# BitLinear feed-forward in a two-layer gated cross-attention kernel: shorter scale arithmetic, weights rounded by GpSimd, limited by VectorE and narrowed by ScalarE, gated bias in the residual

## The chip, the core and the metric

One core of a Trainium2 chip runs the whole program. The metric is the device time of one launch in microseconds (us). The names of the engines in the profile are PE (TensorE matmul), PEld (TensorE weight load), DVE (VectorE), ACT (ScalarE), POOL (GpSimd) and SP (SyncE, which issues all DMAs here).

## What is computed

`x` is 8 blocks of 128 tokens by 256 features. Four sublayers follow one another, each `x = x + tanh(g) * sublayer(layernorm(x))`: a cross attention over 16 heads (layer 0), a BitLinear feed-forward, a chunked causal attention over the context, and a mixture of 8 experts. The change touches the second one:

```python
def _act_quant(x):
    scale = 127.0 / jnp.clip(jnp.max(jnp.abs(x), axis=-1, keepdims=True), EPS, None)
    return jnp.clip(jnp.round(x * scale), -128.0, 127.0) / scale

def _weight_quant(w):
    scale = 1.0 / jnp.clip(jnp.mean(jnp.abs(w)), EPS, None)
    return jnp.clip(jnp.round(w * scale), -1.0, 1.0) / scale

def _bitlinear(x, w, b):          # through _ste: the quantised values are used
    return jnp.einsum('bsd,hd->bsh', _act_quant(x), _weight_quant(w)) + b

h = gelu(_bitlinear(x, w1, b1))   # 256 -> 1024
y = _bitlinear(h, w2, b2)         # 1024 -> 256
```

Both weight matrices have 262,144 elements, held as 128 partitions x 2048. The largest magnitudes are taken per token, the weight scale over the whole matrix.

## The kernel before

The program is written by hand for each engine: every engine has one list of instructions in fixed order, and semaphores (`S[...]`) hold an instruction until its operands are there. Nothing is reordered, so whatever stands behind a waiting instruction waits too. `NB` = 8 blocks; block numbers count from 0.

**Stage 1, layer-0 attention (about 20 to 160 us).** DVE, PE, ACT and POOL run a pipeline over the iterations `i` of 16 steps `k` (on PE and ACT 8 steps `u`). For each block DVE takes 16 row maxima out of PSUM (`row_max`, L761) until `i` = 9; PE writes scores for them into a ring of three PSUM banks (L1121), so it can be at most three ahead of DVE. In the same steps PE computes the scores of an earlier block again (L1153), ACT takes the exponential (`exps`, L548), and PE multiplies by the values (`weigh_values`, L1182). PE may again be at most three banks ahead of ACT. Per block ACT then copies the result out of PSUM (`evac_oz`, L570), PE sums (`swap_sums`, L1199), DVE takes a reciprocal (`recip_sums`, L777), and POOL gates, scales and adds to the residual `xs` (`attn_out`, L433 to L440). DVE then computes the mean and variance (`stats_x0`), POOL the reciprocal root (`rstd_of`, L395 and L396), and DVE quantises the block for the feed-forward (`quantise_x`: L744 normalise, L817 maximum, `scales` L805 to L808, L821 rounding). Rounding is the addition of `ROUND` = 12582912.0 in float32; what reads the result subtracts it.

In that stage DVE also quantises the weights, in three passes each (`quantise_weights`): scale and upper limit, lower limit and rounding, removal of `ROUND` with narrowing to bf16. Those of `w1` lie in `i` = 9 at `k` = 4, 8 and 12, those of `w2` in `i` = 10 at `k` = 7, 8 and 9. The first full quantisation of a block, Q0, follows at (10, 11); Q1 is at (10, 12), Q2 to Q4 at (11, 3) to (11, 5), Q5 at (11, 10), Q6 at (11, 14), all on DVE.

**Stage 2, feed-forward (about 161 to 210 us).** DVE's iteration `i` has `hidden(i-1)` (L892: PSUM times scale plus `b1`), `ffn_out(i-5)` (L905: PSUM times scale plus `b2` into `y_ffn`), statistics (`stats_x1`), and `hidden_scales(i-2)` (L898 maximum, L805 to L808). Between them ACT does the Gelu (L617) and POOL the rounding (`round_hidden`, L466); PE turns the rounded block (`turn_h`, L1260), ACT narrows it (`evac_h`, L623), PE multiplies it (`down`, L1272). For blocks 0 to 4 POOL applies the gate and adds to `xs` (`add_ffn`, L490 and L491), for 5 to 7 DVE (L913). The last iterations already contain the start of stage 3.

**Stage 3, causal attention (about 200 to 280 us), and stage 4, experts (to the end).** In stage 3 DVE subtracts row maxima (`less_max`, L940 and L941), ACT exponentiates, PE turns and multiplies, in a loop over the blocks. The expert weights are loaded by SP into the space of `w1f` and `w2f` once both quantised copies exist; stage 4 reads them from about 279 us on.

## Time and profile before

| | |
|---|---|
| median of three runs | 361.11 us (358.82 to 361.33) |
| the profiled execution's own time | 358.89 us |
| its span, first to last instruction | 357.1 us |
| busy: PE / DVE / ACT / POOL | 282.1 / 290.3 / 189.2 / 120.6 us |
| shares of the chain that ended last: PE / DVE / issue / DMA | 36% / 35% / 10% / 7% |

The chain is followed back from the last instruction; its shares say which engines set the end. Times of day below are microseconds from the start of the span. A row of the order of time gives start, duration, engine, line, operation, output and inputs, how many in a row were merged, and in brackets the idle time before it with what ended it. Durations of two rows can overlap a little, since one instruction starts while the one before still drains.

### The profile page before, as it was taken

The page shows a single profiled execution, that of the slowest core. Times are in us where ns is not written, and L with a number is a line of the kernel's source. Part 1 is how long each engine was busy: PE and PEld are TensorE (multiplying, and loading weights), DVE is VectorE, ACT ScalarE, POOL GpSimd, SP SyncE. Part 2 cuts the span into 40 slices and gives each one's busy share as a digit, 9 for nine tenths or more (in the row PEclk, how much of TensorE's full clock was granted, in tenths as well). Part 3 has the DMA queues.
Part 4 walks back from the last instruction along what each step waited for, and adds up shares of the span by engine and source line. Part 5 has one row for each costly group of instructions (what it writes and reads, how often), then busy time and mean ns, then how long its engine had stood idle before and what let it go on. Part 6 is the DMA issues. An engine that isn't in the chain of part 4 may idle for free.

```text
span 357.1 us, 6095 instructions
## 1 busy us (share of the span) xinstructions
PE 282.1 (79%) x2072; PEld 140.4 (39%) x2082; DVE 290.3 (81%) x598; ACT 189.2 (53%) x331; POOL 120.6 (34%) x184
## 2 busy tenths in 40 slices
PE   2459687886787799884776678888898889999994
PEld 1212342333233333331455344455556534444441
DVE  2489778886879999998999597888886497888885
ACT  3401377866878769763454346667666153333332
POOL 2580413357273556655279631223211000000000
PEclk9999999899999999998899889999999999999998
DMA  5697683746755000700000300000000000000000
GB/s 151 192 311 228 171 261 100 237 140 196 235 169 141 5 4 6 237 0 0 3 0 3 117 1 0 2 3 0 2 0 2 2 1 1 15 15 25 22 15 29
DMA packets 34950, 27.14 MB, mean 76 GB/s; under 512 B 3000, under 2 KB 34248, under 8 KB 34664
## 3 DMA queue, kind: packets, MB, share of 16 engines
q1 hardware_dynamic: 34920, 26.75, 24.7%
q8 instruction: 17, 0.28, 0.3%
q14 instruction: 13, 0.11, 0.1%
HBM read 19.27 MB, written 8.20 MB: 77 GB/s over the span
## 4 chain that ended last, share of the span: by engine, by line
PE 36%; DVE 35%; issue 10%; DMA 7%; ACT 5%; SPq 4%; POOL 2%; ACTq 0%; DVEq 0%; POOLq 0%
PE PS L1386 13%; DVE m L761 6%; DMA maxima<-mrows 4%; DVE m L940 3%; PE PS L1121 3%; DVE qst L941 3%; PE PS L1153 3%; PE PS L1304 3%; DVE recip_z L777 2%; PE PS L1182 2%; PE PS L1333 2%; PE PS L1429 2%; DVE amax L898 2%; DVE wide L892 2%; SPq L268 2%
## 5 line engine op out<-in xcount | busy, mean ns | idle before, releaser
L761 DVE TENSOR_REDUCE m<-PS 128x2 f32<-128x512 f32 x128 | 79.9, 680 | 15.5 <-PE PS L1121 15.1
L548 ACT ACTIVATE wide<-PS 128x512 f32<-128x512 f32 x128 | 68.6, 594 | 27.4 <-PE PS L1153 27.1
L1121 PE MATMUL PS<-kst,qst 64*128 64x256 bf16 x256 | 48.8, 311 | 7.0 <-DMA kst<-qk_rows 4.8
L1153 PE MATMUL PS<-qst,kst 64*128 64x256 bf16 x256 | 41.6, 281 | 13.4 <-DVE m L761 6.5
L1182 PE MATMUL PS<-wide,vz 128*32 128x256 f32 x512 | 41.7, 398 | 1.9 <-ACT ozs L570 1.6
L713 ACT ACTIVATE hr<-hr 128x512 f32<-128x512 f32 x32 | 20.2, 630 | 40.1 <-DVE hr L1006 40.1
L1386 PE MATMUL PS<-w1f,xt 128*128 128x512 f32 x64 | 32.8, 594 | 0.0
L1386 PE MATMUL PS<-w2f,xt 128*128 128x512 f32 x64 | 32.7, 592 | 0.0
L1153 PEld LDWEIGHTS PS<-qst,kst 64*128 64x128 bf16 x256 | 16.4, 96 | 40.4 <-ACT wide L548 19.5
L1006 DVE TENSOR_TENSOR hr<-PS,wide 128x512 f32<-128x512 f32 x32 | 22.0, 689 | 9.2 <-PE PS L1386 8.3
L1050 DVE SCALAR_TENSOR_TENSOR acc<-hr,gates,acc 128x256 f32<-128x256 f32 x56 | 26.9, 481 | 1.2
L667 ACT ACTIVATE qst<-qst 128x1024 f32<-128x1024 f32 x16 | 16.9, 1054 | 18.8 <-DVE qst L941 18.8
L940 DVE TENSOR_REDUCE m<-PS 128x8 f32<-128x1024 f32 x16 | 19.5, 1220 | 6.6 <-PE PS L1304 6.6
L1121 PEld LDWEIGHTS PS<-kst,qst 64*128 64x128 bf16 x256 | 17.0, 100 | 18.0 <-DVE m L761 9.8
L395 POOL TENSOR_SCALAR var_eps<-mv 128x1 f32<-128x1 f32 x32 | 8.7, 271 | 44.0 <-DVE mv L741 43.6
L404 POOL TENSOR_TENSOR rest<-nat,parts 128x512 f32<-128x512 f32 x8 | 9.2, 1154 | 40.0 <-ACT parts L535 31.3
L1333 PE MATMUL PS<-ident,qst 128*128 128x128 f32 x128 | 17.8, 285 | 4.5 <-ACT wide L674 4.3
L396 POOL TENSOR_TENSOR rstd<-var_eps,power 128x1 f32<-128x1 f32 x32 | 20.0, 625 | 2.7
L740 DVE BATCH_NORM_STATS2 stats<-xs 128x6 f32<-128x256 f32 x32 | 13.3, 417 | 8.5 <-DMA xs<-in_x 8.1
L941 DVE TENSOR_TENSOR qst<-PS,m 128x1024 f32<-128x1024 f32 x16 | 19.6, 1224 | 0.5
L674 ACT ACTIVATE wide<-PS 128x1024 f32<-128x1024 f32 x16 | 16.4, 1026 | 5.9 <-PE PS L1333 5.9
L1304 PE MATMUL PS<-kst,nat 64*128 64x512 f32 x64 | 19.0, 672 | 0.0
(142 smaller groups left out, 524.1 us busy)
## 6 DMA issues: line engine op xcount, KB each, us to landing
qst<-qk_rows SPq DMA_DIRECT2D x7, 512.0 KB, 4.1
kst<-qk_rows SPq DMA_DIRECT2D x7, 512.0 KB, 5.5
...
qk_rows<-parts SPq DMA_DIRECT2D x8, 128.0 KB, 3.8
...
```

The costliest lines, as they stand in the source:

```text
L548: act.activation(prob[:, u % 4, 2 * F * e:2 * F * (e + 1)], PS[:, RING + n % RING, :], ACT.Exp, scale=SCALE0).then_inc(S["prob_ready"], 1)
L761: dve.tensor_reduce(m32[:, :, e, pr], PS[:, n % RING, :].rearrange("p (w s) -> p w s", w=2), AX.X, ALU.max, negate=True).then_inc(S["s_max ...
L940: link(dve.tensor_reduce(m1[:, b % 2, hf, :], s, AX.X, ALU.max))
L941: dve.tensor_tensor(dif[:, b % 2, hf * NH2:(hf + 1) * NH2, :], s, m1[:, b % 2, hf, :].unsqueeze(2).broadcast_to([P, NH2, P]), ALU.subtract)\
L1006: dve.tensor_tensor(hb[:, n % 2, :], PS[:, n % 4, :], eb[:, 512 * c:512 * (c + 1)], ALU.add)\
L1050: dve.scalar_tensor_tensor(out=acc[:, b % 2, :], in0=h, scalar=g, in1=acc[:, b % 2, :], op0=ALU.mult, op1=ALU.add).then_inc(S["e_acc"], 1)
L1121: mm = pe.matmul(PS[:, n % RING, tt * F:(tt + 1) * F], qst[head, z, pr, tt * P:(tt + 1) * P], kst[head, z, pr, :], start=True, stop=True)
L1153: mm = pe.matmul(PS[:, RING + n % RING, st * F:(st + 1) * F], kst[head, z, pr, st * P:(st + 1) * P], qst[head, z, pr, :], start=True, stop ...
L1182: mm = pe.matmul(PS[32 * j:32 * j + 32, 6, what * F:(what + 1) * F], w[:, c0:c0 + 32], p, start=(g == 0), stop=(g == 7), skip_group_check= ...
L1304: mm = pe.matmul(PS[:, 2 * hf + q, :], qt[rows, b % 2, hf, :], kz[rows, b % 2, hf, :, :].rearrange("p v s -> p (v s)"), start=False, stop= ...
L1333: mm = pe.transpose(PS[:, 4 + h // 4, (h % 4) * P:(h % 4 + 1) * P], dif[:, b % 2, hf * NH2 + h, :], ident[:, :])
L1386: mm = pe.matmul(PS[:, q, :], xt[:, b, c, :], ew[c][:, 2 * q:2 * q + 2, :].rearrange("p e d -> p (e d)"), start=(c == 0), stop=(c == FC - 1))
```

## The change

It has four parts. (1) `scales` has two operations in place of four: the limit and the division by 127 are one operation, its reciprocal is the scale; the product with the mean of the weights (`inv1`, `inv2`) is made by POOL, for the first six blocks in one operation. (2) The weights are rounded by POOL in one pass, limited by DVE in one pass, and narrowed by ACT in two halves each. (3) The gate `tanh(g)` is multiplied into `inv2` (by `gated_mean`) and into the bias (`b2_gated`), and POOL adds the bias to `xs` ahead of time (`add_bias`); `ffn_out` then writes `xs` itself in one operation, and `add_ffn` and L913 go. (4) In stage 2 the statistics stand behind `hidden_scales` and one iteration earlier. The waits on `w1_done` and `w2_done` go from 3 to 2, as there are two signals each.

```diff
-                pool.tensor_tensor(y_ffn[:, 0, :], ozs[:, 0:F], gate_mask[:, b, :], ALU.mult)
+                pool.tensor_tensor(even_part[:, :], ozs[:, 0:F], gate_mask[:, b, :], ALU.mult)
...
+            def round_weights(w, src, done):
+                pool.wait_ge(S["wscale_done"], 1)
+                pool.tensor_scalar(flat(src), flat(src), wscale[:, w:w + 1], ROUND, ALU.mult, ALU.add)\
+                    .then_inc(S[done], 1)
+            def scale_x(first, end):
+                pool.wait_ge(S["a_scales"], end)
+                pool.tensor_scalar(inv1[:, first:end], amax[:, first:end, 1:2].rearrange("p b a -> p (b a)"),
+                                   wmean[:, 0:1], None, ALU.mult).then_inc(S["inv1_ready"], end - first)
...
+                if i == 12:
+                    scale_x(0, NB - 2)
                 if 5 <= i < NB + 5:
                     attn_out(i - 5)
+                if i == 8:
+                    round_weights(0, w1f, "w1_round")
+                if i == 9:
+                    round_weights(1, w2f, "w2_round")
+                if i == 12:
+                    scale_x(NB - 2, NB - 1)
...
-            def add_ffn(b):
-                pool.wait_ge(S["y_read"], b + 1)
-                link(pool.tensor_scalar(y_ffn[:, b % 2, :], y_ffn[:, b % 2, :], tg[:, 2:3], None, ALU.mult))
-                pool.tensor_tensor(xs[:, b, :], xs[:, b, :], y_ffn[:, b % 2, :], ALU.add).then_inc(S["x1_ready"], 1)
+            def scale_hidden(b):
+                pool.wait_ge(S["h_scales"], b + 1)
+                pool.tensor_scalar(inv2[:, b:b + 1], amax2[:, b, 1:2], gated_mean[:, 0:1], None, ALU.mult)\
+                    .then_inc(S["inv2_ready"], 1)
+            def add_bias(b):
+                pool.wait_ge(S["a_scales"], b + 1)
+                pool.tensor_tensor(xs[:, b, :], xs[:, b, :], b2_gated[:, :], ALU.add).then_inc(S["x0_biased"], 1)
+            pool.wait_ge(S["ld_rest"], 96)
+            pool.tensor_scalar(b2_gated[:, :], b2[:, :], tg[:, 2:3], None, ALU.mult).then_inc(S["b2_ready"], 1)
+            pool.wait_ge(S["b2_ready"], 1)
             for i in range(NB + 7):
-                if 5 <= i < ADDED_BY_POOL + 5:
-                    add_ffn(i - 5)
                 if 2 <= i < NB + 2:
                     round_hidden(i - 2)
-                if 6 <= i < NB + 6:
-                    rstd_of(2, i - 6, "mv2", i - 5, "rstd2")
+                    scale_hidden(i - 2)
+                if i == 3:
+                    scale_x(NB - 1, NB)
+                if 3 <= i < NB + 3:
+                    add_bias(i - 3)
+                if 5 <= i < NB + 5:
+                    rstd_of(2, i - 5, "mv2", i - 4, "rstd2")
...
+            def narrow_weights(src, dst, half, clipped, done):
+                act.wait_ge(S[clipped], 1)
+                part = slice(half * HID, (half + 1) * HID)
+                act.activation(dst[:, :, :].rearrange("p a b -> p (a b)")[:, part],
+                               src[:, :, :].rearrange("p a b -> p (a b)")[:, part], ACT.Copy, bias=-ROUND)\
+                    .then_inc(S[done], 1)
...
+                    if i == LAST - 1 and u in (0, 1):
+                        narrow_weights(w1f, w1q, u, "w1_clip", "w1_done")
...
+            for half in range(2):
+                narrow_weights(w2f, w2q, half, "w2_clip", "w2_done")
...
-                dve.tensor_scalar(mean127[:, :], wmean[:, :], 1.0 / 127.0, None, ALU.mult)
+                dve.tensor_scalar(gated_mean[:, :], wmean[:, 1:2], tg[:, 2:3], None, ALU.mult)
...
-            def quantise_weights(w, src, dst, done, step):
+            def clip_weights(src, rounded, done):
+                dve.wait_ge(S[rounded], 1)
                 src = src[:, :, :].rearrange("p a b -> p (a b)")
-                if step:
-                    dve.wait_ge(S[done], step)
-                if step == 0:
-                    dve.tensor_scalar(src, src, wscale[:, w:w + 1], 1.0, ALU.mult, ALU.min).then_inc(S[done], 1)
-                elif step == 1:
-                    dve.tensor_scalar(src, src, -1.0, ROUND, ALU.max, ALU.add).then_inc(S[done], 1)
-                else:
-                    dve.tensor_scalar(dst[:, :, :].rearrange("p a b -> p (a b)"), src, ROUND, None, ALU.subtract)\
-                        .then_inc(S[done], 1)
-            def scales(a, inv, w, b):
-                link(dve.tensor_scalar(a[:, 1:2], a[:, 0:1], EPS_Q, None, ALU.max))
-                dve.tensor_scalar(inv, a[:, 1:2], mean127[:, w:w + 1], None, ALU.mult)
-                link(dve.reciprocal(a[:, 2:3], a[:, 1:2]))
-                return dve.tensor_scalar(a[:, 3:4], a[:, 2:3], 127.0, None, ALU.mult)
+                dve.tensor_scalar(src, src, ROUND + 1.0, ROUND - 1.0, ALU.min, ALU.max).then_inc(S[done], 1)
+            def scales(a):
+                link(dve.tensor_scalar(a[:, 1:2], a[:, 0:1], EPS_Q, 1.0 / 127.0, ALU.max, ALU.mult))
+                return dve.reciprocal(a[:, 3:4], a[:, 1:2])
...
                 link(dve.tensor_reduce(amax[:, b, 0:1], xn[:, b % 2, :], AX.X, ALU.max, apply_absolute_value=True))
-                link(scales(amax[:, b, :], inv1[:, b:b + 1], 0, b))
+                scales(amax[:, b, :]).then_inc(S["a_scales"], 1)
+                dve.wait_ge(S["a_scales"], b + 1)
...
-                    if i == 9 and k in (4, 8, 12):
-                        quantise_weights(0, w1f, w1q, "w1_done", k // 4 - 1)
-                    if i == 10 and k in (7, 8, 9):
-                        quantise_weights(1, w2f, w2q, "w2_done", k - 7)
+                    if i == 9 and k == 6:
+                        clip_weights(w1f, "w1_round", "w1_clip")
+                    if i == 10 and k == 8:
+                        clip_weights(w2f, "w2_round", "w2_clip")
...
+                dve.wait_ge(S["inv1_ready"], b + 1)
...
-                scales(amax2[:, b, :], inv2[:, b:b + 1], 1, b).then_inc(S["h_scales"], 1)
+                scales(amax2[:, b, :]).then_inc(S["h_scales"], 1)
...
-                if b >= 2:
-                    dve.wait_ge(S["x1_ready"], min(b - 1, ADDED_BY_POOL))
-                dve.scalar_tensor_tensor(out=y_ffn[:, b % 2, :], in0=PS[:, 6, 0:F], scalar=inv2[:, b:b + 1],
-                                         in1=b2[:, :], op0=ALU.mult, op1=ALU.add).then_inc(S["y_read"], 1)
+                dve.wait_ge(S["inv2_ready"], b + 1)
+                dve.wait_ge(S["x0_biased"], b + 1)
+                dve.scalar_tensor_tensor(out=xs[:, b, :], in0=PS[:, 6, 0:F], scalar=inv2[:, b:b + 1],
+                                         in1=xs[:, b, :], op0=ALU.mult, op1=ALU.add).then_inc(S["y_read"], 1)
             def stats_x1(b):
-                if b < ADDED_BY_POOL:
-                    dve.wait_ge(S["x1_ready"], b + 1)
-                else:
-                    dve.wait_ge(S["y_read"], b + 1)
-                    link(dve.scalar_tensor_tensor(out=xs[:, b, :], in0=y_ffn[:, b % 2, :], scalar=tg[:, 2:3],
-                                                  in1=xs[:, b, :], op0=ALU.mult, op1=ALU.add))
+                dve.wait_ge(S["y_read"], b + 1)
...
-                if 6 <= i < ADDED_BY_POOL + 6:
-                    stats_x1(i - 6)
-                if ADDED_BY_POOL + 5 <= i < NB + 5:
-                    stats_x1(i - 5)
                 if 2 <= i < NB + 2:
                     hidden_scales(i - 2)
+                if 5 <= i < NB + 5:
+                    stats_x1(i - 5)
```

On DVE, from the last row maxima of `i` = 9 onward (`w1f`, `w2f` weights in float32, `w1q` in bf16), before:

```order
L796 TENSOR_SCALAR w1f<-w1f,wscale 128x2048
L761 TENSOR_REDUCE m<-PS 128x2 x4
L798 TENSOR_SCALAR w1f<-w1f 128x2048
L761 TENSOR_REDUCE m<-PS 128x2 x4
L777 RECIPROCAL recip_z<-PS 128x256
L800 TENSOR_SCALAR w1q<-w1f 128x2048
L761 TENSOR_REDUCE m<-PS 128x2 x3
...
L796 TENSOR_SCALAR w2f<-w2f,wscale 128x2048
L798 TENSOR_SCALAR w2f<-w2f 128x2048
L800 TENSOR_SCALAR w2q<-w2f 128x2048
```

The row maxima in it hold PE back, the reciprocal frees a bank of PSUM, and Q0 follows behind the last row. The same place now, with Q0 and the next reciprocal:

```order
L839 TENSOR_SCALAR w1f<-w1f 128x2048
L806 TENSOR_REDUCE m<-PS 128x2 x6
L822 RECIPROCAL recip_z<-PS 128x256
L806 TENSOR_REDUCE m<-PS 128x2 x3
...
L839 TENSOR_SCALAR w2f<-w2f 128x2048
L789 TENSOR_SCALAR xn<-xs,mv,rstd 128x256
L853 TENSOR_REDUCE amax<-xn 128x1
L843 TENSOR_SCALAR amax<-amax 128x1
L844 RECIPROCAL amax<-amax 128x1
L858 TENSOR_SCALAR rest<-xn,amax 128x256
L822 RECIPROCAL recip_z<-PS 128x256
```

Six passes over weights have become two, and the one of `w1` now stands behind two more row maxima. On ACT the narrowing of `w1` has come between the exponentials (L581, before L548) of `i` = 10; now:

```order
L603 ACTIVATE ozs<-PS 128x512
L581 ACTIVATE wide<-PS 128x512 x2
L613 ACTIVATE w1q<-w1f 128x1024
L581 ACTIVATE wide<-PS 128x512 x2
L613 ACTIVATE w1q<-w1f 128x1024
L581 ACTIVATE wide<-PS 128x512 x2
L588 ACTIVATE mrows<-PS 32x256
```

Before, six exponentials stood there in one row. On POOL an iteration of stage 2 reads, before and, below the dots, now:

```order
L490 TENSOR_SCALAR y_ffn<-y_ffn,tg 128x256
L491 TENSOR_TENSOR xs<-xs,y_ffn 128x256
L466 TENSOR_SCALAR hr<-wide,amax 128x1024
L395 TENSOR_SCALAR var_eps<-mv 128x1
L396 TENSOR_TENSOR rstd<-var_eps,power 128x1
...
L488 TENSOR_SCALAR hr<-wide,amax 128x1024
L512 TENSOR_SCALAR inv<-amax,gated_mean 128x1
L518 TENSOR_TENSOR xs<-xs,b_gated 128x256
L394 TENSOR_SCALAR var_eps<-mv 128x1
L395 TENSOR_TENSOR rstd<-var_eps,power 128x1
```

The rounding of the hidden block now stands first in the iteration; the gate's 256-wide pass has gone and a one-column operation has come.

## Rows read from the trace of the kernel before

**Rows 1.** Stretches: length, then busy PE, PEld, DVE, ACT, POOL (instructions), clock, DMA.

```profile
124.00:139.00 15.00, 13.09 (x154) 5.19 (x154) 14.93 (x23) 11.37 (x23) 8.01 (x10) 1.00 0.02 4
180.00:197.00 17.00, 11.87 (x92) 9.12 (x92) 16.34 (x43) 8.88 (x9) 14.40 (x19) 1.00 0.00 1
197.00:214.00 17.00, 11.61 (x56) 6.70 (x54) 12.76 (x26) 6.59 (x11) 8.02 (x16) 0.80 0.17 62
272.00:357.00 85.00, 74.83 (x256) 36.34 (x254) 63.33 (x160) 29.06 (x51) 1.74 (x4) 0.98 0.04 13
```

**Rows 2.** DVE in order of time: weights, start of Q0, reciprocals of blocks 5, 6.

```profile
127.19 1.28 DVE L796 TENSOR_SCALAR w1f<-w1f,wscale 128x2048 f32<-128x2048 f32 x1
...
136.02 1.16 DVE L800 TENSOR_SCALAR w1q<-w1f 128x2048 bf16<-128x2048 f32 x1
...
143.57 0.82 DVE L744 TENSOR_SCALAR xn<-xs,mv,rstd 128x256 f32<-128x256 f32 x1
...
146.30 1.75 DVE L777 RECIPROCAL recip_z<-PS 128x256 f32<-128x256 f32 x1
...
149.79 1.75 DVE L777 RECIPROCAL recip_z<-PS 128x256 f32<-128x256 f32 x1
```

**Rows 3.** PE in order of time: last score for a maximum, two sums.

```profile
134.58 0.28 PE L1121 MATMUL PS<-kst,qst 64*128 64x256 bf16 x1
...
143.24 1.13 PE L1199 MATMUL PS<-ozs,swap_z 128*128 128x256 f32 x4
...
148.36 1.13 PE L1199 MATMUL PS<-ozs,swap_z 128*128 128x256 f32 x4
```

**Rows 4.** ACT in order of time, end of stage 1 and first Gelus.

```profile
144.79 2.06 ACT L548 ACTIVATE wide<-PS 128x512 f32<-128x512 f32 x4 [1.02 <-PE PS L1153]
147.05 0.60 ACT L570 ACTIVATE ozs<-PS 128x512 f32<-128x512 f32 x1 [0.19 <-issue]
...
167.17 2.25 ACT L617 ACTIVATE wide<-wide 128x1024 f32<-128x1024 f32 x2 [5.86 <-DVE wide L892]
```

**Rows 5.** POOL in order of time: block 3 added, two roots, first hidden rounding.

```profile
122.33 0.72 POOL L440 TENSOR_TENSOR xs<-xs,attn 128x256 f32<-128x256 f32 x1
...
140.05 1.16 POOL L395 TENSOR_SCALAR var_eps<-mv 128x1 f32<-128x1 f32 x1 [1.50 <-DVE mv L741]
...
152.12 0.29 POOL L395 TENSOR_SCALAR var_eps<-mv 128x1 f32<-128x1 f32 x1 [2.41 <-DVE mv L741]
...
170.78 1.12 POOL L466 TENSOR_SCALAR hr<-wide,amax 128x1024 f32<-128x1024 f32 x1 [0.94 <-DVE amax L808]
```

**Rows 6.** DVE in order of time: hidden(0), one period of stage 2, the last scale.

```profile
165.96 2.37 DVE L892 SCALAR_TENSOR_TENSOR wide<-PS,inv,b 128x1024 f32<-128x1024 f32 x2
...
185.92 1.28 DVE L892 SCALAR_TENSOR_TENSOR wide<-PS,inv,b 128x1024 f32<-128x1024 f32 x1
...
189.29 0.15 DVE L805 TENSOR_SCALAR amax<-amax 128x1 f32<-128x1 f32 x1
...
189.87 1.28 DVE L892 SCALAR_TENSOR_TENSOR wide<-PS,inv,b 128x1024 f32<-128x1024 f32 x1
...
196.81 0.15 DVE L808 TENSOR_SCALAR amax<-amax 128x1 f32<-128x1 f32 x1
```

**Rows 7.** POOL in order of time: block 4 added, then hidden block 7 rounded.

```profile
196.15 0.94 POOL L490 TENSOR_SCALAR y_ffn<-y_ffn,tg 128x256 f32<-128x256 f32 x1
197.18 0.72 POOL L491 TENSOR_TENSOR xs<-xs,y_ffn 128x256 f32<-128x256 f32 x1
198.00 1.26 POOL L466 TENSOR_SCALAR hr<-wide,amax 128x1024 f32<-128x1024 f32 x1
```

**Rows 8.** DVE in order of time: outputs 6 and 7, then block 2 normalised.

```profile
204.50 0.48 DVE L905 SCALAR_TENSOR_TENSOR y_ffn<-PS,inv,b 128x256 f32<-128x256 f32 x1 [2.84 <-PE PS L1272]
205.02 0.48 DVE L913 SCALAR_TENSOR_TENSOR xs<-y_ffn,tg,xs 128x256 f32<-128x256 f32 x1
...
210.06 0.40 DVE L744 TENSOR_SCALAR xn<-xs,mv,rstd 128x256 f32<-128x256 f32 x1
```

More of the change, by code:

```diff
@@ L119, in gated_cross_attention_blocks @@
         wscale = sb("wscale", [P, 2])
-        mean127 = sb("mean127", [P, 2])
+        gated_mean = sb("gated_mean", [P, 1])
+        b2_gated = sb("b2_gated", [P, F])
         xs = sb("xs", [P, NB, F])
@@ L169, in gated_cross_attention_blocks @@
         hq = sb("hq", [P, 2, HC, P], bf16)
-        y_ffn = sb("y_ffn", [P, 2, F])
+        even_part = sb("even_part", [P, F])
         flat_k = kst[:, :, :, :].rearrange("p a b c -> p (a b c)").bitcast(f32)
@@ L366, in _ @@
                          (ow[:, :, :], out_w.rearrange("(c p) f -> p c f", p=P)), (ob[:, :], bcast(out_b, P)))
-            sp.wait_ge(S["w1_done"], 3)
-            sp.wait_ge(S["w2_done"], 3)
+            sp.wait_ge(S["w1_done"], 2)
+            sp.wait_ge(S["w2_done"], 2)
             for c in range(FC):
@@ L432, in attn_out @@
                     pool.wait_ge(S["gate_ready"], 2)
-                pool.tensor_tensor(y_ffn[:, 0, :], ozs[:, 0:F], gate_mask[:, b, :], ALU.mult)
+                pool.tensor_tensor(even_part[:, :], ozs[:, 0:F], gate_mask[:, b, :], ALU.mult)
                 pool.tensor_tensor(attn[:, :], ozs[:, F:2 * F], gate_odd[:, b, :], ALU.mult).then_inc(S["o_gated"], 1)
                 pool.wait_ge(S["o_gated"], b + 1)
-                link(pool.tensor_tensor(attn[:, :], attn[:, :], y_ffn[:, 0, :], ALU.add))
+                link(pool.tensor_tensor(attn[:, :], attn[:, :], even_part[:, :], ALU.add))
                 pool.wait_ge(S["z_recip"], b + 1)
@@ L1240, in up @@
                 if b == 0:
-                    pe.wait_ge(S["w1_done"], 3)
+                    pe.wait_ge(S["w1_done"], 2)
                     pe.wait_ge(S["s_max"], 16 * NB)
@@ L1266, in down @@
                 if b == 0:
-                    pe.wait_ge(S["w2_done"], 3)
+                    pe.wait_ge(S["w2_done"], 2)
                     pe.wait_ge(S["o_read"], NB)
```

7 lines of the change are left out of this document (4 added, 3 removed).

## The prediction

> **What bounds the kernel now.** I read the stretches of the span first, then each engine's order of time around the edited lines. In the last stretch of stage 1 that still has row maxima, from 124 to 139 us, DVE is busy 14.93 of 15 us and PE 13.09; in stage 2, from 180 to 197, DVE is busy 16.34 of 17, POOL 14.40 and PE 11.87 [rows 1]. So DVE sets the pace in both places where the change takes work from it. The last stretch is another matter: from 272 to 357 PE is busy 74.83 of 85 us and DVE 63.33 [rows 1], and nothing in it is edited, so it can only start earlier. The question at each place is how much DVE may run ahead before PE, ACT or POOL holds it.
>
> All times below are those of the profiled execution: span 357.1, own time 358.89 us.
>
> **Step 1, weights of w1 in iteration 9.** A pass over 128x2048 lasts 1.28 us on DVE, about 1.2 from start to start [rows 2]. PE depends on DVE there only until its last score for a maximum, at 134.58 us [rows 3]. Two of the three passes over w1 stand ahead of the row maxima that release it, the third behind. Now one stands ahead. PE can thus be earlier by one pass, 1.2 us. Bounds: 0, if PE's own work fills the time (13.09 of 15 is near), and 1.2.
>
> **Step 2, ACT's two narrowings of w1.** They come between the exponentials of iteration 10. The trace has no such operation; ACT's Gelu on 128x1024 from SBUF is the nearest row, two in 2.25 us [rows 4], so 1.1 each and 2.2 us together. Behind them, before ACT copies block 6 out of PSUM at 147.05, ACT has idle stretches of 1.02 and 0.19 us [rows 4], which can take up 1.2. I charge 1.0 and keep 0 and 2.2 as bounds. PE cannot get past this, as it is at most three banks ahead of ACT. Steps 1 and 2 together: the sum of block 5 on PE (143.24 us) and that of block 6 (148.36) [rows 3] come about 0.2 us earlier, between 1.2 earlier and 2.2 later.
>
> **Step 3, DVE from there to the first hidden(0).** DVE loses two passes of w1 and two of w2, 4 x 1.2 = 4.8 us, so Q0, which starts at 143.57, could start at 138.8. It then meets a wait. The reciprocal of block 5 starts at 146.30 [rows 2] and needs PE's sum, 143.24 + 1.13 = 144.4 [rows 3], about 144.2 to 144.5 in the new order. The gain there is 1.9, not 4.8. The reciprocal of block 6, at 149.79 [rows 2], needs 148.36 + 1.13 = 149.5 less 0.2, so 149.3: only 0.5 us is left of all the weight passes. What is late next is PE and ACT, not DVE. From this reciprocal DVE has unbroken work again up to hidden(0) at 165.96 [rows 6]: Q2 to Q6, each with the scale arithmetic. Four operations take 189.87 - 189.29 = 0.58 us [rows 6]; two of them go, 0.29. Five times that is 1.5 us. Step 3 gives 0.5 + 1.5 = 2.0 us at hidden(0), between -0.4 and 3.0 by the bounds of steps 1 and 2.
>
> **Is POOL's rounding in time?** An operation with the same pair of functions, L466 on 128x1024, lasts 1.12 us [rows 5]; for 2048 columns I take twice that, 2.24. The bounds are 1.12 and, by the slowest rate of a one-input operation there (L490, 0.94 us for 256 columns [rows 7]), 7.5 us. POOL is free after block 3 at 122.33 + 0.72 = 123.05 [rows 5], so w1 is rounded at about 125.3. DVE's pass comes two row maxima behind the old place at 127.19 [rows 2], after 128. For w2, POOL must first add block 4: its reciprocal ended just before 136.02 [rows 2], now 1.2 earlier at 134.8, two operations of 0.72 follow, so POOL is free at 136.4 and has rounded by 138.6, before DVE arrives at 138.8 or so. Even if DVE had to wait, nearly 2 us of slack remain, for its pass (1.2) and Q0 (146.30 - 143.57 = 2.7 less 0.3) end near 142.4 and the sum of block 5 is there at 144.2. So I cost both at nothing; the cover is the row maxima for w1 and PE's late sum for w2. POOL's root L395 lasts 1.16 us at 140.05 beside DVE's passes over w2, against 0.29 at 152.12 [rows 5]. With one pass instead of three that delay shrinks.
>
> The Trainium skill speaks against the move: "GPSIMD Engine Reference", section 4.1 Engine selection, tells one not to put elementwise work on GpSimd, about two times slower than VectorE for two inputs and near line rate for one, and section 3.1 has 4497 ns for 2048 float32 columns with two inputs. By an estimate with that figure w2 would be rounded 2.3 us later; of the slack 1.8 us cover that, the half microsecond left would delay the reciprocal of block 5 but not that of block 6, and the sum would not change.
>
> **Step 4, ACT's narrowing of w2.** It lies after the last copy of stage 1 and before the first Gelu, where ACT is idle for 5.86 us at the end of which hidden(0) releases it [rows 4]. 2.2 us fit, and the table load fits beside them. Cost nothing; without that cover 2.2. The expert weights are then loaded some 17 us later, and are needed over 100 us after that.
>
> **Step 5, stage 2 up to DVE's last scale.** hidden_scales loses 0.29 us eight times, Q7 once: 9 x 0.29 = 2.6. The period of 189.87 - 185.92 = 3.95 us [rows 6] becomes 3.66. POOL must follow: it loses L490 and L491 (0.94 + 0.72 [rows 7]) for blocks 0 to 4 and gains an addition of 0.72 and a one-column operation (0.29 by L395 [rows 5]) in each, so 0.65 less in a period. It was busy 14.40 of 17 [rows 1], 3.35 in 3.95, and comes to about 2.7 to 3.3. The product with the gate for the bias (0.94) stands ahead of the first rounding, before which POOL is idle 0.94 [rows 5]: at most 0.3 us late for one block, with slack behind it on DVE. New waits of DVE (inv1, inv2, the biased xs) ask for things that POOL makes one to three iterations ahead.
>
> **Step 6, the passage into stage 3.** DVE's last scale ends at 196.81 + 0.15 = 196.96 [rows 6], but POOL rounds block 7 only at 198.00, since it is adding block 4 [rows 7]: 1.0 us. Behind that rounding stand PE's turn, the first scores, down(6), and ffn_out(6), before which DVE waits 2.84 us for PE [rows 8]. Now POOL rounds at once, so this chain is 1.0 earlier. Then L913 (0.48 [rows 8], 0.5 with its link) goes twice before block 2 is normalised at 210.06 [rows 8]: 1.0. The statistics moved behind hidden_scales fall into DVE's waits. Step 6 gives 2.0 us; bounds 0, if ACT's exponentials or the scores of stage 3 hold instead, and 2.5.
>
> **The sum.** 2.0 + 2.6 + 2.0 = 6.6 us. The span becomes 350.5 and that execution's time 352.3 us. The three runs shown have a median 2.2 us above the profiled one, so by them it is 354.5. I take the middle, 353.4 us.
>
> **The rivals.**
>
> *ACT's narrowing lengthens stage 1.* For it: ACT and PE alternate there with idle stretches of about 1 us only [rows 4]. Against it: PE itself should be 1.2 earlier. If 2.2 us are paid and PE gains nothing, hidden(0) gains 2.4 less and the sum is 4.2: 354.7 by the profiled execution, 356.9 by the median.
>
> *The passage gives nothing.* Stage 3 is a chain over PE, ACT and DVE; if its first exponential and not DVE's normalising sets its pace, step 6's 2.0 go: sum 4.6, 354.3 to 356.5.
>
> *POOL's rounding is a new wait.* At 7.5 us, w1 would be ready at 130.6 and DVE would stand for over 2 us with row maxima behind it, for which PE waits. w2 would be ready near 146; with the limiting pass and Q0 (1.2 + 2.4) the reciprocal of block 5 starts at 149.6 and, with it (1.75) and Q1 (1.5) done, that of block 6 at 152.9 in place of 149.3: 3.6 us later. Sum 3.0: 355.9 to 358.1. Against it is the row of L466, over three times as fast per column as L490. The change would then not do what it says for the weights.
>
> *More than forecast.* If ACT's idle time takes up the narrowing wholly, PE keeps its 1.2: sum 7.6 to 8.5, 350.4 to 353.5.
>
> *Slower, by TensorE's clock.* In the stretch from 197 to 214, with PE busy 11.61 of 17 us, the granted clock is 0.80, so part of it ran at 1.2 GHz; in the last 85 us it is 0.98 [rows 1]. If a more broken start made the last stretch run at a lower mean, each 0.01 would cost 0.85 us. The 6.6 are gone at 0.90, and 10.2 us, slower by 1%, are reached at 0.86: 362.5 and up. Against it: PE's order is untouched, and after the equally broken passage the clock was 0.98.
>
> **How the numbers follow.** Forecast 0.54, ACT's narrowing 0.14, no gain in the passage 0.11, POOL's rounding 0.07, more than forecast 0.10, clock 0.04. The likeliest gives 353.4 us, by itself 352 to 355. The range for 8 in 10 reaches over the first two rivals and to the better case: 350.4 to 357.2. Faster by over 1%, about what a measurement of this kernel can tell from no change, is under 357.5: the forecast, the better case, most of the first two rivals, 0.86. Within 1%: POOL's rounding and what is left of the two, 0.10. Slower by over 1%: 0.04.
>
> **What would show it.** Right: DVE has a wait of 1 to 3 us before the reciprocal of block 5, released by PE's sum; the sum of block 6 lies within 1 us of 148.4; hidden(0) is near 164.0; the period of stage 2 is 3.66; POOL rounds block 7 within 0.2 us of its scale; block 2 is normalised near 203.5. Wrong: DVE waits at a limiting pass for POOL; the sum of block 6 comes after 149.5; the period stays near 3.95; or the interval from block 2's normalising to the end, 357.1 - 210.06 = 147.0 us, grows by more than 1.

## The result, and the profile after

The changed kernel takes 358.65 us (median of 20 runs, 354.16 to 365.05); the kernel before, beside it, 360.14 us (median of 20, 356.64 to 365.79). The ratio is 0.993, interval 0.9901 to 0.9959. The medians are over all executions; the ratios, here and below, leave out those more than 1.5% above the fastest of their kernel, among them the profiled ones of the changed kernel and, below, of e7 and e3. The forecast was 353.4 us in a range of 350.4 to 357.2: a gain of about 1.8% was expected, 0.7% came, and the time lies above the range. The profiled execution of the changed kernel is no faster than that of before: own time 359.93 us against 358.89, span 358.1 against 357.1. So what has to be found are the 7.6 us between this span and the forecast one of 350.5. They are more than the executions as a whole miss: by the ratio 2.5 us of the 6.6 came, so 4.1 are missing. The profiled execution of the changed kernel lies 1.3 us above its median, that of the kernel before 1.25 below.

Head of the page of the changed kernel: busy times, granted clock in 40 slices of the span, shares of the chain that ended last.

```profile
PE 285.4 (80%) x2072; PEld 140.8 (39%) x2082; DVE 284.8 (80%) x559; ACT 191.7 (54%) x335; POOL 122.4 (34%) x196
...
PEclk9999999999999969999899998999999889999998
...
PE 40%; DVE 25%; DMA 11%; issue 10%; ACT 7%; SPq 6%; POOL 1%; ACTq 0%; DVEq 0%; POOLq 0%
```

DVE has 5.5 us less work than before, and its share of the chain fell from 35% to 25%; PE's rose from 36% to 40%. The work was taken away, but PE now ends more of the waits. The clock row has one slice at 6, behind 125 us, where the page of before has a 9.

**Stage 1.** DVE of the changed kernel in order of time, from the reciprocal of block 3 to hidden(0):

```profile
120.28 1.75 DVE L822 RECIPROCAL recip_z<-PS 128x256 f32<-128x256 f32 x1
...
123.79 0.21 DVE L813 CAST mparts<-m 128x32 bf16<-128x32 f32 x1
124.03 1.77 DVE L815 TENSOR_TENSOR mparts<-m,mparts 128x32 bf16<-128x32 f32 x1
...
131.14 0.69 DVE L806 TENSOR_REDUCE m<-PS 128x2 f32<-128x512 f32 x1 [0.88 <-PE PS L1152]
131.75 1.22 DVE L839 TENSOR_SCALAR w1f<-w1f 128x2048 f32<-128x2048 f32 x1
...
137.58 1.75 DVE L822 RECIPROCAL recip_z<-PS 128x256 f32<-128x256 f32 x1
...
141.31 1.84 DVE L815 TENSOR_TENSOR mparts<-m,mparts 128x32 bf16<-128x32 f32 x1
...
148.79 1.76 DVE L822 RECIPROCAL recip_z<-PS 128x256 f32<-128x256 f32 x1 [2.41 <-PE PS L1230]
...
153.61 1.76 DVE L822 RECIPROCAL recip_z<-PS 128x256 f32<-128x256 f32 x1 [1.23 <-PE PS L1230]
...
168.67 2.37 DVE L930 SCALAR_TENSOR_TENSOR wide<-PS,inv,b 128x1024 f32<-128x1024 f32 x2
```

The reciprocals answer to [rows 2], hidden(0) to [rows 6]. The row maxima of a block are split into two bf16 parts: a cast (L813), then a subtraction (L815). That subtraction, 128x32, takes 1.77 and 1.84 us here. The same instruction of the kernel before:

```profile
123.37 0.19 DVE L770 TENSOR_TENSOR mparts<-m,mparts 128x32 bf16<-128x32 f32 x1
```

POOL of the changed kernel at the same time:

```profile
122.97 0.72 POOL L439 TENSOR_TENSOR xs<-xs,attn 128x256 f32<-128x256 f32 x1
123.79 1.98 POOL L447 TENSOR_SCALAR w1f<-w1f,wscale 128x2048 f32<-128x2048 f32 x1
...
141.10 2.02 POOL L447 TENSOR_SCALAR w2f<-w2f,wscale 128x2048 f32<-128x2048 f32 x1
```

The rounding takes 1.98 us, near the 2.24 assumed. It starts 0.24 us before the subtraction and ends, at 125.77, as the subtraction does, at 125.80; the second time they end at 143.12 and 143.15. PE, in order of time:

```profile
126.74 0.37 PE L1184 MATMUL PS<-qst,kst 64*128 64x256 bf16 x1 [2.15 <-DVE m L806]
...
127.28 1.08 PE L1213 MATMUL PS<-wide,vz 128*32 128x256 f32 x8
```

PE waits 2.15 us for the row maxima that stand behind the subtraction. Then eight products of L1213 take 1.08 us, where the kernel before has 0.64 at the full clock:

```profile
122.99 0.64 PE L1182 MATMUL PS<-wide,vz 128*32 128x256 f32 x8
```

By stretches of the changed kernel, with the columns of [rows 1], the granted clock is 0.70 behind the wait, so much of it ran at the lower of the two levels (1.2 GHz); from 137 on it is 1.00 again:

```profile
126.50:137.00 10.50, 10.26 (x94) 4.49 (x94) 8.61 (x16) 5.70 (x12) 3.91 (x7) 0.70 0.01 3
137.00:145.00 8.00, 6.51 (x79) 2.12 (x75) 7.90 (x11) 7.97 (x15) 5.54 (x7) 1.00 0.01 2
```

**Stage 2 and the passage.** DVE of the changed kernel:

```profile
187.58 1.28 DVE L930 SCALAR_TENSOR_TENSOR wide<-PS,inv,b 128x1024 f32<-128x1024 f32 x1
...
191.24 1.28 DVE L930 SCALAR_TENSOR_TENSOR wide<-PS,inv,b 128x1024 f32<-128x1024 f32 x1
...
194.88 0.91 DVE L789 TENSOR_SCALAR xn<-xs,mv,rstd 128x256 f32<-128x256 f32 x1
...
197.53 0.16 DVE L844 RECIPROCAL amax<-amax 128x1 f32<-128x1 f32 x1
...
207.64 0.40 DVE L789 TENSOR_SCALAR xn<-xs,mv,rstd 128x256 f32<-128x256 f32 x1
```

The period is 191.24 - 187.58 = 3.66 us, as forecast from [rows 6]. From hidden(0) to the end of the last scale, at 197.69, it is 29.02 us, before 31.00: 1.98 less, where 2.6 was forecast. Two normalisings (194.88 and 198.15) take 0.91 in place of 0.40, beside POOL's roundings of hidden blocks (L488, at 194.53 and 197.79, 1.12 us each); the second of them lies in the passage already. From the last scale to the normalising of block 2 it is 9.95, before 210.06 - 196.96 = 13.10: 3.15 less, where 2.0 was forecast. POOL rounds block 7 at once (before, at 198.00, it came 1.0 us late, [rows 7]):

```profile
197.79 1.12 POOL L488 TENSOR_SCALAR hr<-wide,amax 128x1024 f32<-128x1024 f32 x1 [0.19 <-DVE amax L844]
```

**The rest.** From the normalising of block 2 to the end it is 358.1 - 207.64 = 150.5 us, before 147.0, though nothing is edited there. PE of the changed kernel ran at the lower clock in two places where the kernel before has short rows: the granted clock is 0.87 from 216 to 224 us and 0.66 from 280 to 290. The scores of a block, four of L1335, take 2.08 us once instead of 1.13; the second two products of the experts take 2.05 instead of 1.10:

```profile
215.41 2.08 PE L1335 MATMUL PS<-kst,nat 64*128 64x512 f32 x4
...
283.91 2.05 PE L1417 MATMUL PS<-w1f,xt 128*128 128x512 f32 x2
```

The kernel before had one such stretch in the passage, which the changed one has not, so the passage gained more than the change gave it:

```profile
201.20 2.08 PE L1304 MATMUL PS<-kst,nat 64*128 64x512 f32 x4
```

From the normalising of block 2 to the first product of the experts (278.79 before, 277.99 now) it is 70.35 us in place of 68.73, and from there to the end 80.1 in place of 78.3: 1.6 and 1.8 us more, with one of the two places in each.

The account against the forecast span: hidden(0) at 168.67, not 164.0: 4.7 later. Stage 2 0.6 less gain, passage 1.15 more, the rest 3.45 longer. 4.7 + 0.6 - 1.15 + 3.45 = 7.6 us. The experiments go to the 4.7.

### The profile page after: what moved, and what is told of

Its sections match the earlier page's. It is cut to its first block, busy times and chain, and to the rows that moved or that the text cites. A ratio compares the mean times of both kernels' runs of the same rounds, so it can differ in the third digit from the quotient of the medians.

```text
span 358.1 us, 6078 instructions
## 1 busy us (share of the span) xinstructions
PE 285.4 (80%) x2072; PEld 140.8 (39%) x2082; DVE 284.8 (80%) x559; ACT 191.7 (54%) x335; POOL 122.4 (34%) x196
## 4 chain that ended last, share of the span: by engine, by line
PE 40%; DVE 25%; DMA 11%; issue 10%; ACT 7%; SPq 6%; POOL 1%; ACTq 0%; DVEq 0%; POOLq 0%
PE PS L1417 16%; DMA maxima<-mrows 4%; DMA qk_rows<-parts 4%; PE PS L1213 4%; PE PS L1184 4%; DVE m L806 3%; ACT wide L581 3%; DVE m L973 3%; DVE qst L974 3%; PE PS L1335 3%; SPq L267 3%; DVE amax L936 3%; PE PS L1460 2%; PE PS L1364 2%; DMA qst<-maxima 2%
## 5 line engine op out<-in xcount | busy, mean ns | idle before, releaser
L806 DVE TENSOR_REDUCE m<-PS 128x2 f32<-128x512 f32 x128 | 80.1, 681 | 17.6 <-PE PS L1152 17.0
L581 ACT ACTIVATE wide<-PS 128x512 f32<-128x512 f32 x128 | 68.5, 595 | 29.3 <-PE PS L1184 29.1
L1213 PE MATMUL PS<-wide,vz 128*32 128x256 f32 x512 | 42.7, 406 | 1.7 <-ACT ozs L603 1.4
L1417 PE MATMUL PS<-w1f,xt 128*128 128x512 f32 x64 | 34.6, 624 | 0.0
L1417 PE MATMUL PS<-w2f,xt 128*128 128x512 f32 x64 | 33.9, 612 | 0.0
L1364 PE MATMUL PS<-ident,qst 128*128 128x128 f32 x128 | 17.0, 276 | 5.8 <-ACT wide L719 5.4
L1417 PEld LDWEIGHTS PS<-w2f,xt 128*128 128x128 f32 x64 | 12.7, 199 | 16.4 <-issue 16.4
L395 POOL TENSOR_TENSOR rstd<-var_eps,power 128x1 f32<-128x1 f32 x32 | 18.3, 571 | 2.7
```

Source lines behind the costliest of these rows:

```text
L581: act.activation(prob[:, u % 4, 2 * F * e:2 * F * (e + 1)], PS[:, RING + n % RING, :], ACT.Exp, scale=SCALE0).then_inc(S["prob_ready"], 1)
L806: dve.tensor_reduce(m32[:, :, e, pr], PS[:, n % RING, :].rearrange("p (w s) -> p w s", w=2), AX.X, ALU.max, negate=True).then_inc(S["s_max ...
L1213: mm = pe.matmul(PS[32 * j:32 * j + 32, 6, what * F:(what + 1) * F], w[:, c0:c0 + 32], p, start=(g == 0), stop=(g == 7), skip_group_check= ...
L1364: mm = pe.transpose(PS[:, 4 + h // 4, (h % 4) * P:(h % 4 + 1) * P], dif[:, b % 2, hf * NH2 + h, :], ident[:, :])
L1417: mm = pe.matmul(PS[:, q, :], xt[:, b, c, :], ew[c][:, 2 * q:2 * q + 2, :].rearrange("p e d -> p (e d)"), start=(c == 0), stop=(c == FC - 1))
```

## The experiments

As starts differ by up to 3 us between executions, long before the edits, I measure stage 1 from the reciprocal of block 3 to hidden(0), called D here: before 165.96 - 119.63 = 46.33, changed 168.67 - 120.28 = 48.39. The forecast was 44.33.

**e1: the rounding waits until the maxima are split.** POOL's rounding is held until DVE has done the subtraction; nothing else changes.

```diff
             def round_weights(w, src, done):
                 pool.wait_ge(S["wscale_done"], 1)
+                pool.wait_ge(S["m_parts"], 2 * (NB - 1 + w))
```

> The changed kernel with one more wait: POOL starts each rounding of weights only once DVE has split the maxima of the block (two operations at the end of its iteration). Theory A (POOL's rounding holds up DVE's subtraction with two inputs in SBUF): both subtractions last 0.19 us again in place of 1.77 and 1.84, PE has no wait of 2.15 us at 126.7 and keeps 2.4 GHz there, and the first hidden(0) comes 3 to 4 us earlier (near 165 us with the same start); the time falls by 3 to 4 us against the changed kernel, ratio to the kernel before 0.980 to 0.986. Rival B (ACT's narrowing sets the end of stage 1): the subtraction gets short, but hidden(0) moves by less than 1 us and the ratio stays at 0.993. Rival C (the gain is lost in the clock of stages 3 and 4): hidden(0) moves, the whole does not.

356.75 us median, ratio 0.9849 (0.977 to 0.9929), span 351.0, clock 0.982. Both subtractions are short again:

```profile
123.39 0.19 DVE L816 TENSOR_TENSOR mparts<-m,mparts 128x32 bf16<-128x32 f32 x1
123.69 1.89 DVE L807 TENSOR_REDUCE m<-PS 128x2 f32<-128x512 f32 x3
...
145.20 1.76 DVE L823 RECIPROCAL recip_z<-PS 128x256 f32<-128x256 f32 x1 [2.32 <-PE PS L1231]
...
150.02 1.76 DVE L823 RECIPROCAL recip_z<-PS 128x256 f32<-128x256 f32 x1 [1.24 <-PE PS L1231]
...
165.08 2.37 DVE L931 SCALAR_TENSOR_TENSOR wide<-PS,inv,b 128x1024 f32<-128x1024 f32 x2
```

D is 165.08 - 119.66 = 45.42: the collision cost 48.39 - 45.42 = 2.97 us. The rest of the miss in D, 45.42 - 44.33 = 1.1, has another cause. POOL's rounding now lies beside three row maxima (L807, at 123.69):

```profile
123.76 1.97 POOL L448 TENSOR_SCALAR w1f<-w1f,wscale 128x2048 f32<-128x2048 f32 x1 [0.68 <-DVE mparts L816]
```

They take 1.89 us, as three of them did at 125.90 in the changed kernel with POOL idle. So the neighbour matters: the same rounding holds the subtraction for its whole length and the row maxima not at all.

**e2: the rest of the change, weights as before.** DVE quantises the weights in its three passes at the old places; ACT and POOL have no part in it.

```diff
-                    if i == 9 and k == 6:
-                        clip_weights(w1f, "w1_round", "w1_clip")
-                    if i == 10 and k == 8:
-                        clip_weights(w2f, "w2_round", "w2_clip")
+                    if i == 9 and k in (4, 8, 12):
+                        quantise_weights(0, w1f, w1q, "w1_done", k // 4 - 1)
+                    if i == 10 and k in (7, 8, 9):
+                        quantise_weights(1, w2f, w2q, "w2_done", k - 7)
```

> The changed kernel, but the weights quantised by DVE in three passes each as before. Theory A: no rounding on POOL, so the subtractions last 0.19 us; stage 2 and the passage into stage 3 still give 2.6 + 2 us: ratio 0.985 to 0.988, better than the changed kernel's 0.993. Rival B, by which the weights part is neutral and stage 2 gives little: ratio 0.991 to 0.995, as the changed kernel. Rival C (clock later on): period of stage 2 at 3.65 us in place of 3.95, but the stages behind it longer by as much.

355.48 us, ratio 0.9764 (0.9681 to 0.9847), span 351.3. D is 165.24 - 120.30 = 44.94. The kernel without the edit of the weights beats the changed one, and by D it is 0.5 us better than even e1. Of the 46.33 - 44.94 = 1.4 us, 1.1 came behind the reciprocal of block 6, where DVE has unbroken work and shorter scales.

**e3: the edit of the weights alone**, in the kernel before; scales, bias and statistics as before. The new `round_weights`, `clip_weights` and `narrow_weights` come in with it.

```diff
+                if i == 8:
+                    round_weights(0, w1f, "w1_round")
+                if i == 9:
+                    round_weights(1, w2f, "w2_round")
```

> The kernel before with only the weights part of the change (rounded by POOL, limited by DVE, narrowed by ACT). Theory A: the held subtractions (2 x 1.6 us) and the slower PE behind them cost more than the passes saved: ratio 1.002 to 1.008, hidden(0) 1 to 4 us later than 165.96. Rival B: the passes saved show, ratio 0.995 to 0.999.

362.29 us, ratio 1.0025 (0.9978 to 1.0072), span 363.3, clock 0.953. The subtractions are slow again, with nothing of the other parts there:

```profile
122.31 1.77 DVE L795 TENSOR_TENSOR mparts<-m,mparts 128x32 bf16<-128x32 f32 x1
```

D is 168.16 - 118.56 = 49.60, 3.3 us worse than before. The ratio shows 0.9 us of it, and its interval takes in 1, so the time alone shows neither a loss nor a gain. In the profile no later stage gives anything back: from hidden(0) to the normalising of block 2, at 213.03, it is 44.87 us (before 44.10), from there to the end 150.3 (147.0). Why the ratio is no higher stays open.

**e4: as e1, and DVE narrows the weights, not ACT.** One pass over 128x2048 each, that of w1 ahead of the reciprocal of block 5, that of w2 behind the row of Q0.

```diff
-                    if i == LAST - 1 and u in (0, 1):
-                        narrow_weights(w1f, w1q, u, "w1_clip", "w1_done")
...
+                    if i == 10 and k == RECIP_AT:
+                        narrow_by_dve(w1f, w1q, "w1_clip", "w1_done")
+                    if i == 10 and k == 13:
+                        narrow_by_dve(w2f, w2q, "w2_clip", "w2_done")
```

> As e1, but DVE narrows both weights in one pass each in iteration 10, where it waits for PE's sums, and ACT narrows nothing. Theory A with B as its second part: ACT's 2.2 us in iteration 10 delay the sums of PE by about 1 us, so hidden(0) comes up to 1 us earlier than in e1; ratio lower than e1 by 0.001 to 0.003. If ACT's narrowing is hidden: the same as e1 or 1 us slower, as DVE's waits are no longer there to take the passes.

353.59 us, ratio 0.9822 (0.9765 to 0.988), span 351.0. D is 164.66 - 119.92 = 44.74, 0.7 better than e1. PE's sums of blocks 5 and 6, in e1 and in e4:

```profile
144.03 1.13 PE L1231 MATMUL PS<-ozs,swap_z 128*128 128x256 f32 x4
148.85 1.13 PE L1231 MATMUL PS<-ozs,swap_z 128*128 128x256 f32 x4
```

```profile
142.93 1.13 PE L1237 MATMUL PS<-ozs,swap_z 128*128 128x256 f32 x4
148.22 1.13 PE L1237 MATMUL PS<-ozs,swap_z 128*128 128x256 f32 x4
```

From the reciprocal of block 3 these are 24.37 and 29.19 in e1, 23.01 and 28.30 in e4, and 23.61 and 28.73 in the kernel before [rows 3]. So ACT's narrowing costs PE 1.4 us at block 5 and 0.9 at block 6, and PE gains only 0.6 and 0.4 from DVE's earlier row maxima.

**e5: the collision alone.** The kernel before, with one more operation on POOL at the place of each rounding. It works on `hr`, whose values stage 2 overwrites before it reads them, so it changes only time.

```diff
                     attn_out(i - 5)
+                if i in (8, 9):
+                    pool.wait_ge(S["wscale_done"], 1)
+                    pool.wait_ge(S["w1_abs"], 2)
+                    big = hr[:, :, :].rearrange("p a b -> p (a b)")
+                    link(pool.tensor_scalar(big, big, wscale[:, 0:1], ROUND, ALU.mult, ALU.add))
```

> The kernel before, unchanged but for one operation of POOL on a scratch tile (scale and round 128x2048 float32, read from SBUF and written to SBUF, nobody uses the result) at each of the two places where the change rounds the weights. Theory A (the pair of operands in SBUF is what waits): DVE's subtraction of the split lasts 1.7 to 1.9 us at both places, the row maxima beside it stay at 0.69, PE waits about 2 us and its clock falls; ratio 1.003 to 1.009. Rival D (the delay came from the other parts, such as ACT's narrowing or the order of waits): the subtraction stays at 0.19 us and the time is the same.

363.55 us, ratio 1.012 (1.007 to 1.017). One operation of 2 us on POOL, twice, whose result nobody reads, costs 1.2%, more than the 0.3 to 0.9% expected. D is 170.38 - 120.08 = 50.30, 4.0 more than before: 1.8 up to the reciprocal of block 4 and 2.2 behind it. DVE in order of time:

```profile
123.83 1.77 DVE L775 TENSOR_TENSOR mparts<-m,mparts 128x32 bf16<-128x32 f32 x1
...
141.22 1.67 DVE L773 CAST mparts<-m 128x32 bf16<-128x32 f32 x1
```

and PE:

```profile
126.54 0.37 PE L1158 MATMUL PS<-qst,kst 64*128 64x256 bf16 x1 [2.15 <-DVE m L766]
...
127.08 1.08 PE L1187 MATMUL PS<-wide,vz 128*32 128x256 f32 x8
```

That is the pattern of the changed kernel, in a kernel with none of its edits: the subtraction held, PE waiting 2.15 us, the lower clock behind it. The second time POOL had started first by enough to catch the cast, and it was held instead.

**e6: the same with an operation that only writes.** `pool.memset(big, 0.0)` in the place of e5's `tensor_scalar`.

> As e5, but the operation of POOL only writes: a fill of the same 128x2048 scratch tile, about 1.9 us by the fill of 128x1024 in 0.95. If the two meet in reading SBUF: the subtraction stays at 0.19 us and the ratio at 1.000. If any long operation of POOL holds it up: 1.6 to 1.8 us again, as in e5.

363.81 us, ratio 1.0125 (1.0064 to 1.0187). POOL, then DVE:

```profile
124.44 1.80 POOL L464 MEMSET hr<- 128x2048 f32 x1
```

```profile
124.60 1.68 DVE L773 CAST mparts<-m 128x32 bf16<-128x32 f32 x1
126.31 0.19 DVE L775 TENSOR_TENSOR mparts<-m,mparts 128x32 bf16<-128x32 f32 x1
```

D is 170.22 - 121.08 = 49.14, 2.8 more than before. The cast, one input, is held by an operation that reads nothing. Whether the subtraction would be held by it, the run can't tell: by then the memset had ended. So e6 does not separate reads from writes for the subtraction, as it was meant to.

**e7: the changed kernel once more**, to see whether its profile is typical.

> The changed kernel once more, for its trace: whether the lower clock of TensorE at the start of the experts (284 to 290 us) belongs to it. If it does: clock near 0.66 there again and 3 us lost behind the first experts. If it varies from run to run: full clock there, span near 354.5, while the subtractions of 1.8 us and the lower clock from 125 to 142 stay.

359.12 us, ratio 0.9972 (0.9937 to 1.0008), span 359.6. The interval takes in 1: by itself this round shows no gain. D is 170.24 - 121.82 = 48.42, in the first profile 48.39; the rest after the normalising of block 2 is 150.4 us, again longer than 147.0. The loss in stage 1 repeats to 0.03 us.

**e8: e4's kernel once more.**

> The kernel of e4 once more, beside the changed kernel on one chip: by the traces (hidden(0) 3.4 us earlier at the same start, and no slow clock in stage 1) its runs lie 3 to 6 us under those of the changed kernel, ratio to the kernel before 0.978 to 0.986.

352.68 us, ratio 0.9809 (0.9758 to 0.986), span 353.0. D is 44.73, in e4 44.74. But the rest is 353.0 - 204.02 = 149.0 us, in e4 147.0. PE at the second two products of the experts:

```profile
278.79 2.05 PE L1424 MATMUL PS<-w1f,xt 128*128 128x512 f32 x2
```

In e4's profile these ran at the full clock. One kernel has its low stretch there in one execution and not in another, at a cost of 2 us. The kernel of e2 and e11 does the same: from the first product of the experts to the end it is 78.3 us in e2 and 80.5 in e11. So the 1.8 us of that part come and go with the execution, and are not shown to belong to the change. The 1.6 us between the normalising of block 2 and the first product are there in both profiles of the changed kernel and in e9, and in no other.

**e9 and e10: the wait of e1 for one of the two roundings.** Which of the two collisions costs?

```diff
+                if w == 0:
+                    pool.wait_ge(S["m_parts"], 2 * (NB - 1 + w))
```

e10 has `w == 1`.

> The changed kernel with the wait of the first experiment for w1 alone: POOL rounds w1 behind the subtraction that splits the maxima of iteration 8, and w2 as in the change. Theory (the first collision is the one that costs, as PE then waits with row maxima behind; at the second DVE has 2.4 us of waiting for PE in front of it anyway): the first subtraction takes 0.19 us, the second still about 1.8, PE has no wait of 2.15 us behind the first, the reciprocal of block 5 starts near 145.2 and hidden(0) near 165, ratio 0.98 to 0.985. Rival (each collision costs about the same, since the maxima of either have a transfer behind them that PE's second scores need): the reciprocal of block 5 starts near 147, hidden(0) near 167, ratio near 0.988 to 0.992.

> The same wait for w2 alone: w1 is rounded as in the change, w2 behind the subtraction of iteration 9. Theory (the first collision is what costs): the first subtraction takes 1.8 us, PE waits about 2.1 us for it and runs at the lower clock afterwards, the reciprocal of block 5 starts near 148.5 and hidden(0) near 168.5, ratio 0.993 to 0.997, as the change itself. Rival (the collisions share the loss): hidden(0) near 166.5 to 167, ratio near 0.988 to 0.992.

e9: 354.48 us, ratio 0.9817 (0.9764 to 0.987). e10: 358.04 us, ratio 0.9934 (0.9895 to 0.9973). DVE of e9, with the second collision left in:

```profile
122.99 0.19 DVE L817 TENSOR_TENSOR mparts<-m,mparts 128x32 bf16<-128x32 f32 x1
...
137.32 1.84 DVE L817 TENSOR_TENSOR mparts<-m,mparts 128x32 bf16<-128x32 f32 x1
...
144.80 1.76 DVE L824 RECIPROCAL recip_z<-PS 128x256 f32<-128x256 f32 x1 [2.42 <-PE PS L1232]
```

D is 164.68 - 119.26 = 45.42 in e9, equal to e1 with no collision at all, and 169.78 - 120.77 = 49.01 in e10. The second 1.65 us lie in the 2.4 us for which DVE waits anyway; the first collision costs all of the 3 us. In e10 it costs even 3.6, and hidden(0) came at 169.78, not near 168.5: 1.2 of them lie between the reciprocals of blocks 4 and 5, where its clock fell a second time (0.71 from 145 to 150 us, in the changed kernel 1.00). The clock goes with it. From 126.5 to 137 us, first e9, then e10:

```profile
126.50:137.00 10.50, 9.21 (x112) 3.97 (x112) 9.73 (x14) 8.03 (x17) 5.67 (x9) 1.00 0.02 5
```

```profile
126.50:137.00 10.50, 9.47 (x98) 4.25 (x102) 9.02 (x16) 5.87 (x12) 4.49 (x8) 0.84 0.02 5
```

In e10 PE waited 2.14 us at 127.23, in e9 0.55 at most there.

**e11: e2's kernel once more**, beside e9.

> The kernel of the second experiment again, the changed kernel with the weights quantised as before, to place it against the version whose rounding waits and whose narrowing DVE does (0.981 and 0.982). Theory (the weight part is worth under 1 us in the time even without its collision, as PE's sums hold DVE): hidden(0) near 165.2 and a ratio of 0.978 to 0.984, the same as that version. Rival (three passes less on DVE are worth their 3.6 us): a ratio of 0.99, 3 us behind it.

353.97 us, ratio 0.9828 (0.9782 to 0.9873). D is 164.00 - 119.08 = 44.92, in e2 44.94.

All kernels, D in us and the ratio to before:

| kernel | D | ratio |
|---|---|---|
| before | 46.33 | 1 |
| changed; again (e7) | 48.39; 48.42 | 0.993; 0.997 |
| both roundings wait (e1) | 45.42 | 0.985 |
| rounding of w1 waits (e9) | 45.42 | 0.982 |
| rounding of w2 waits (e10) | 49.01 | 0.993 |
| weights as before (e2; e11) | 44.94; 44.92 | 0.976; 0.983 |
| e1, narrowed by DVE (e4; e8) | 44.74; 44.73 | 0.982; 0.981 |
| weights part alone (e3) | 49.60 | 1.0025 |
| before, POOL reads and writes (e5) | 50.30 | 1.012 |
| before, POOL only writes (e6) | 49.14 | 1.0125 |

Every version without the first collision is faster than the kernel before by 1.5 to 2.4%, and e2, e4, e8, e9 and e11 lie wholly below the interval of the changed kernel, too. Their intervals overlap, so no best one is named. The division of the weights among engines brings nothing that the time shows over three passes on DVE: 0.2 us in D at its best (e4), against 3.5 us lost as it was made.

## Why the prediction was wrong

**What bounds the kernel**: right about DVE in stage 2, and about stage 1 as far as PE holds DVE at the sums.

**Is POOL's rounding in time?** This is the step that failed. It asked who waits for the rounding, and answered rightly: nobody (w1 was rounded at 125.77, forecast 125.3; DVE's pass came at 131.75 with no wait for POOL; w2 at 143.12, the pass at 143.62). Then it cost both at nothing. What it left out is what the rounding does to DVE while it runs. POOL was free after adding block 3, in the place where DVE splits the maxima. The step had a row of such a delay in its hand, L395 at 1.16 instead of 0.29 us [rows 5], and read it as DVE delaying POOL, which would shrink, never the other way round. It had one the other way round, too: DVE's L744 takes 0.82 us at 143.57 [rows 2] and 0.40 at 210.06 [rows 8], and beside the long one POOL was at work:

```profile
142.79 1.45 POOL L416 TENSOR_TENSOR vsb<-vsb,bv 128x256 f32<-128x256 f32 x1
```

It ends at 144.24, DVE's normalising at 144.39. e5 shows the cost by itself, e1 and e9 show it gone.

The subtraction was held for 1.6 us, and 3 us were lost: behind it PE had a wait of 2.15 us and ran on at the lower clock. That the wait and the clock come together is seen in the change, e5 and e10, against e9. No run separates them wholly. But up to the reciprocal of block 4, with the same hold and the same wait, the changed kernel lost 2.96 us against e1 at a clock of 0.70 and e10 2.35 at 0.84, so some of the 3 us, 0.6 at least by an estimate from these two, is the clock's.

The Trainium skill has this rule in "SBUF — State Buffer", section "Who interferes with whom": VectorE and GpSimd share a port pair, one of them holds it for its whole instruction, and a VectorE instruction with two inputs in SBUF contends with a GpSimd instruction that reads SBUF; a cast contends in its 2-port modes, a reduction never. The traces agree in each point that they meet: subtraction 0.19 to 1.77, cast 0.20 to 1.67, and the three row maxima beside the rounding in e1 are not held. The prediction weighed GpSimd's speed by the skill's words, and not this section.

**Steps 1 and 2**: mis-sized. PE should gain 1.2 us and pay 1.0; e4 and e1 show a gain of 0.6 and 0.4, and a price of 1.4 and 0.9, at blocks 5 and 6. The sums are 0.8 and 0.5 us later than before instead of 0.2 earlier. The bound of zero for PE's gain was named and not taken, though PE was 13.09 of 15 us busy [rows 1].

**Step 3**: the waits were seen rightly: DVE waits 2.4 us for PE's sum of block 5 and 1.2 for that of block 6, so the passes taken from DVE save nothing. Of the 1.5 us for shorter scales, 1.1 came: from the reciprocal of block 6 to hidden(0) it is 15.06 us in the changed kernel, in e1 and e2, before 16.17. Together: 0.7 + 0.4 = 1.1 us, the rest of the miss in D that e1 left. The other 0.65 us of hidden(0) lie ahead of the reciprocal of block 3 and vary between executions.

**Step 4** held: the two narrowings of w2 (1.0 each) cost nothing before the first Gelu.

**Step 5**: period right at 3.66; 1.98 us of 2.6 came, the rest lost to two normalisings beside POOL's roundings (0.62 in place of 0.41 at 174.22, 0.91 in place of 0.41 at 194.88), again DVE held by POOL, a cost that the step did not look for.

**Step 6**: POOL rounds block 7 within 0.2 us, as said; 3.15 us came for 2.0, but most of it because PE's first scores ran at the full clock here (1.13 us at 200.97), and not before (2.08). e6, whose stage 2 and passage are those of the kernel before, has them at 1.13 us too (at 205.02), and normalises block 2 at

```profile
212.73 0.40 DVE L749 TENSOR_SCALAR xn<-xs,mv,rstd 128x256 f32<-128x256 f32 x1
```

That is 11.12 us behind its last scale, at 201.61. So about 2.0 of the 3.15 us are that stretch and 1.2 the change: this term was too large as well, and a low stretch in the profile of before hid it, which was luck.

**The rival of the clock** gave the clock a chance of 0.04, in the last stretch alone. There it was 0.94 in the profile of the changed kernel against 0.98 before [rows 1]:

```profile
274.00:358.00 84.00, 76.32 (x242) 36.36 (x240) 62.72 (x158) 26.74 (x47) 1.75 (x4) 0.94 0.04 13
```

By its price of 0.85 us per 0.01 that would be 3.4 us; 1.8 were measured, so the price was twice too high. And it had no eye for the clock in stage 1, where it fell to 0.70. Why the rest is longer in both profiles of the changed kernel, 150.5 and 150.4, and 147.0 in e1, e4 and e10, stays open; e8 and e11 show only that 2 us of it can come and go in one kernel. Of the 4.1 us that the ratio misses, most are the 3.0 of the collision.

**The rival "POOL's rounding is a new wait"** had the place right and the mechanism wrong: no instruction of DVE stood at a semaphore for POOL in the changed kernel.
